# Routing kernel: ranking and scatters moved ahead, weight fetches behind them, plain gathers into six buffers behind the last row load

## The chip, the cores and the metric

One core of a Trainium2 chip runs the whole program. The metric is device microseconds for one execution, the median of several runs. Engines are named as the profile names them: PE (TensorE), ACT (ScalarE), DVE (VectorE), POOL (GpSimd), and SP, which only issues transfers.

## The reference, cut to what matters

```python
x = x + ga * attention(layernorm(x) * (1 + ca) + sa)       # B=2, T=1024, D=128, 16 heads of 8
h = layernorm(x) * (1 + cb) + sb
xt = h.reshape(n, d)
shared = relu(xt @ sW1 + sb1) @ sW2 + sb2
probs = softmax(xt @ router_W + router_b)                  # 15 experts
top_p, top_i = top_k(probs, 3);  cw[n, top_i] = top_p
y = einsum(relu(einsum(xt, eW1) + eb1), eW2) + eb2         # every expert
x = x + gb * (shared + einsum('ned,ne->nd', y, cw))
```

## The kernel before, in words

The 2 x 1024 tokens are four quarters ("stages" 0 to 3, 512 tokens each). Attention comes first: 171 units, in each of which PE makes scores (L1536), ACT takes exponentials (L831) and PE sums (L1631). Every two sections (a section is 32 blocks) the sums leave PSUM: DVE copies them (`evacuate`, L1136) and later takes their transpose (`take_turn`). Beside the units, each engine has a written-out list of side work, keyed by unit number (`ROUTE`, `RANK_UNIT`, `RANKING`, `BIASES_UNIT`, `SPLIT_W2`, `SPLIT_W1`). PE does a side transpose when it comes to that unit; ACT likewise does its exponentials of logits; DVE has no clock of its own: it runs down its list and stops only at an operation that waits for something.

The feed-forward part treats the quarters in two ways.

**Sorted quarters (0 and 1).** Each of the 1024 tokens goes to three experts. Once the choices of both quarters are known, PE counts ranks (`rank` side work) and DVE works out, in the eight functions of `RANKING`, the line of every token copy in a sorted list (the sixth, `lines`, signals `line_ok`; the eighth signals `et_ok`, the expert of each tile). POOL then scatters the token rows to `xs_d` in DRAM: 3 rounds (k = 0, 1, 2) of 8 indirect transfers (L755), and each round waits until the one before has landed. POOL's list is strictly in order; ahead of the scatters stand three calls of `root_guess` (L677), one for each of the quarters 0, 1 and 2, and each waits for DVE's variance of that quarter (L975, at the first unit of `ROUTE[p]`). The sorted list has 38 tiles of 128 tokens in 10 groups of 4. SP fetches, per tile, the expert number into a register (L563) and then its two weight matrices (L564, 128 KB), per group the token rows (`tile_rows`, L570; seven buffers, so rows 7, 8 and 9 follow the first stores), and later stores the results to `ys_d` (`tile_store`, L575). For a group PE transposes (L1670), multiplies up (L1681) and down (L1691); ACT writes inputs (L878) and outputs (L887); DVE the hidden layer (L1389). This tile stage has steps s = 0 to 11. `TAIL_SIDE` puts between them the routing work of quarter 3. At the end POOL gathers the results: 24 indirect transfers (L769, and L766 which add into the same buffer).

**Dense quarters (2 and 3).** All 15 experts and the shared layer run over all tokens: 32 jobs, 16 for each quarter. A job is three up matmuls, a gating by DVE with the expert's weights row (`gate_hidden`, L1372), a relu by ACT (L860), the low part by DVE (`low_part`, L1380) and three down matmuls (L1733 to L1736). The weight rows of a quarter are written to `cw_d` (`routing`, L580) and come back spread over the partitions (`row_chunk`, L591, 4 experts each, four chunks for a quarter). In job 22 of DVE's list stands `stage_sum(0)`, which waits for the gathers of quarter 0; `stage_sum(1)` comes after the last job. Then two transposes, two additions and the last stores.

Of the kernel before, what the change touches and what calls it, by code (L numbers as in the profile page):

```python
# [5 lines left out]
F32 = mybir.dt.float32  # L6
# [3 lines left out]
ALU = mybir.AluOpType  # L10
# [3 lines left out]
B, T, D = 2, 1024, 128  # L14
# [3 lines left out]
E, K = 15, 3  # L18
# [5 lines left out]
NG = H // G  # L24
GF = G * HD
CH = 512
# [16 lines left out]
CHUNK = 4  # L43
# [38 lines left out]
BIAS_UNIT = 18  # L82
SECOND_UNIT = 27
GATEROW_UNIT = 74
ROUTE = ((47, 50, 54, 59, 62), (91, 94, 98, 103, 106), (131, 134, 138, 143, 146))
# [19 lines left out]
SIDE = {}  # L105
for _u, _use in side_units():
    SIDE.setdefault(_u, []).append(_use)
TAIL_SIDE = {0: [("turn", PAIRS - 1, 0, 0)], 3: [("back", 0, 0, 0)], 5: [("back", 1, 0, 0), ("h2T", LAST, 0, 0)],
             7: [("logit", LAST, 0, 0)]}
JOB_SIDE = {5: [("cwT", LAST, 0, 0)], EXPERTS + LAG + 1: [("back", SORTED, 0, 0)]}  # L110
# [17 lines left out]
def gated_jobs(g):  # L128
    return g + 1 - shared_jobs(g)
# [20 lines left out]
def adaln_block(nc, x, ipw, router_w, router_b, sw1, sb1, sw2, sb2, ew1, eb1, ew2, eb2, cvec, wmod, out,  # L150
                force_exact=False):
    ctx = ExitStack()
    with ctx:  # L153
# [6 lines left out]
        def sem(name):  # L160
            return ctx.enter_context(nc.semaphore(name))
# [84 lines left out]
        def as_words(tile):  # L246
            return tile[:].bitcast(F32).rearrange("p s t -> p (s t)")
# [23 lines left out]
        yacc = [QQ[k][:, 0:CH].bitcast(F32).rearrange("p (c d) -> p c d", d=D) for k in range(SORTED)]  # L271
# [96 lines left out]
        rows_ld = [sem(f"rows_ld{j}") for j in range(CHUNKS)]  # L368
        tri_ok = sem("tri_ok")
        zero_ok = sem("zero_ok")  # L370
        zero_wr = sem("zero_wr")
# [58 lines left out]
        def over_classes(row, n=C):  # L430
            return row.unsqueeze(1).broadcast_to((128, n, row.shape[-1]))
# [31 lines left out]
        def twice(tile):  # L463
            return as_f32(tile).unsqueeze(1).broadcast_to((128, 2, CH))

        def row_buffer(k):
            return as_words(KK[k % NG]).rearrange("p (k t) -> p k t", t=CH)

        @block.sync
        def _(sp):  # L470
# [107 lines left out]
            def routing(p):  # L578
                sp.wait_ge(taken, USE["cwT", SORTED + p, 0, 0])
                sp.dma_start(cw_d[p], cwT[:, SORTED + p]).then_inc(cw_wr[p], 16)  # L580

            def row_chunk(k):

                p, j = k // CHUNKS, k % CHUNKS
                lo, hi = CHUNK * j, min(E, CHUNK * (j + 1))
# [5 lines left out]
                sp.dma_start(row_buffer(k)[:, 0:hi - lo], cw_d[p:p + 1, lo:hi].broadcast_to((128, hi - lo, CH))  # L591
                             ).then_inc(rows_ld[j], 16)

            sp.wait_ge(et_ok, 1)
            sp.wait_ge(wcat_wr, 32)
            for g in range(4):
                tile_weights(g)
            sp.wait_ge(scat, 16 * TOKENS * K)
            for g in range(XRING):
                tile_rows(g)  # L600
            for g in (4, 5, 8):
                tile_weights(g)
            routing(0)
            for g in (6, 7, 9):
                tile_weights(g)
            for g in range(GROUPS):
# [9 lines left out]
            def store(p):  # L616
                sp.dma_start(tokens(out, p), att[p][:]).then_inc(out_wr, 16)

            sp.wait_ge(sum_ok[0], 1)
            store(0)  # L620
            sp.wait_ge(taken, USE["back", SORTED, 0, 0])
            store(SORTED)
            sp.wait_ge(sum_ok[1], 1)
            store(1)
            for k, c in enumerate(END_PARTS):
# [22 lines left out]
        def _(pool):  # L648
# [90 lines left out]
            def line_of(i, k):  # L739
                return bass.IndirectOffsetOnAxis(ap=line[:, 0, K * i + k:K * i + k + 1].bitcast(U32), axis=0)  # L740
# [16 lines left out]
            root_guess(0, QC)  # L757
            for k in range(YRING):
                pool.wait_ge(y_wr[k], 16 * len(range(k, GROUPS, YRING)))
            for k in range(K):  # L760
                for s in range(SORTED):
                    if k:
                        pool.wait_ge(gath[s], 16 * QC * k)
                    for i in range(QC * s, QC * (s + 1)):
                        if k:
                            p.indirect_dma_start(yacc[s][:, i % QC], None, ys_d, line_of(i, k), compute_op=ALU.add  # L766
                                                 ).then_inc(gath[s], 16)
                        else:
                            p.indirect_dma_start(yacc[s][:, i % QC], None, ys_d, line_of(i, k)).then_inc(gath[s], 16)  # L769

        @block.scalar
        def _(act):
# [126 lines left out]
            for s in range(GROUPS + 2):  # L899
                if s < GROUPS:  # L900
                    tile_inputs(s)
                if s in (1, 3):
                    shared_hidden(s // 2)
                if s in (2, 4):
                    gated_sum(s // 2 - 1)
                if s == 5:
# [3 lines left out]
                if s == 8:  # L910
                    exp_logits(LAST)
                if s >= 2:
                    tile_outputs(s - 2)
# [12 lines left out]
        def _(dve):  # L926
# [268 lines left out]
            def probabilities(p):  # L1195
                dve.wait_ge(lexp, p + 1)
                link(v.tensor_reduce(lred[:, 1], l1, AX.X, ALU.add))
                link(v.reciprocal(lred[:, 2], lred[:, 1]))
                link(v.tensor_tensor(l0, l1, over_experts(lred[:, 2]), ALU.mult))
                for c in range(QC):  # L1200
                    last = v.max(top[:, c], l0[:, c])
                link(last)

            def best_experts():
                for c in range(QC):
                    last = v.max_index(topi[:, c], top[:, c], l0[:, c])
                link(last)
                link(v.tensor_copy(topf[:], topi[:]))
# [149 lines left out]

            def row_of(p, e):
                k = CHUNKS * p + e // CHUNK  # L1360
                dve.wait_ge(rows_ld[k % CHUNKS], 16 * (p + 1))
                return row_buffer(k)[:, e % CHUNK]

            def gate_hidden(g):

# [25 lines left out]
                last.then_inc(hid_ok, 1)  # L1391

            evacuate(PAIRS - 1)
            for s in range(GROUPS + 1):
                if s:
                    tile_hidden(s - 1)
                for use in TAIL_SIDE.get(s, []):
                    if use[0] == "h2T":
                        dve.wait_ge(taken, USE[use])
                        split_rows(LAST)  # L1400
                    else:
                        takers[use[0]](use)
                if s == 1:
                    second_moments(LAST)
                if s == 2:
                    link(inverse_root(0, QC, link))
                if s == 3:
                    normal_rows(LAST)
                if s == 8:
                    probabilities(LAST)  # L1410
                if s == 9:
                    best_experts()
            weights(LAST)

            def stage_sum(p):
                dve.wait_ge(gath[p], 16 * QC * K)
                part = xT[0].rearrange("p (c d) -> p c d", d=D)
                link(v.tensor_tensor(part, yacc[p], over_classes(gaterow, QC), ALU.mult))
                a = att[p][:]
                v.tensor_tensor(a, a, part, ALU.add).then_inc(sum_ok[p], 1)  # L1420
                dve.wait_ge(sum_ok[p], 1)

            for g in range(JOBS + 1):
                if g < JOBS and g % EXPERTS:
                    gate_hidden(g)
                if g and (g - 1) % EXPERTS not in PLAIN:
                    low_part(g - 1)
                for use in JOB_SIDE.get(g, []):
                    takers[use[0]](use)
                if g == EXPERTS + LAG + 3:  # L1430
                    stage_sum(0)
            stage_sum(1)
            for k, c in enumerate(END_PARTS):
                dve.wait_ge(end_mm, k + 1)
# [394 lines left out]
```

## Time and profile before

| | us |
|---|---|
| median of 3 runs (365.57 to 368.73) | 367.84 |
| the profiled execution, its own time | 369.53 |
| its span, first to last instruction | 368.0 |
| PE busy / ACT busy / DVE busy | 320.1 / 286.5 / 161.8 |
| POOL busy | 93.6 |

Times in the rows below are us from the start of the span. A stretch of the profile has a stage with a limit of its own: ACT's exponentials until 262, then the tile stage, then the 32 jobs; idle time in brackets stands before an instruction and names what ended it. "SPq" is a transfer issued by SP's queue.

### The profile page before, as it was taken

The numbers are of one execution on the slowest core, as the hardware profiler recorded it, in microseconds if no ns is written. First come the engines' busy times: TensorE is split into PE (matmuls) and PEld (weight loads), VectorE is DVE, ScalarE is ACT, GpSimd is POOL, SyncE is SP. The second block draws the span as 40 slices with busy tenths as digits, with TensorE's granted clock in tenths as the row PEclk, the third lists the DMA queues.
The fourth block names the chain that finished last, engine by engine and source line by source line (L and its number), as shares of the span: only waits on it lengthen the run. The fifth ranks groups of instructions, "written<-read, shape, count | busy, mean of one in ns | idle before, by whom it ended". The sixth has DMA issues, their size and how long they took to land. (4 is left out here: it accounts for less than half of the span.)

```text
span 368.0 us, 6501 instructions
## 1 busy us (share of the span) xinstructions
PE 320.1 (87%) x2355; PEld 143.7 (39%) x2355; DVE 161.8 (44%) x504; ACT 286.5 (78%) x284; POOL 93.6 (25%) x105
## 2 busy tenths in 40 slices
PE   3888899999899999899999799898999699996291
PEld 2542222222332322232322233232477677764270
DVE  7894014333342400514722674010364488861582
ACT  2779989999999999999999989999665564431241
POOL 3892000621000000100000136763010003888800
PEclk9999989999999999999999999999999999999586
DMA  7688999333000499910000005423744996742401
GB/s 215 238 325 275 280 373 317 97 111 149 2 3 0 164 290 378 372 30 2 0 2 0 3 14 149 129 85 89 234 113 124 319 381 227 281 110 36 94 9 62
DMA packets 39556, 55.94 MB, mean 152 GB/s; under 512 B 3872, under 2 KB 22850, under 8 KB 38752
## 3 DMA queue, kind: packets, MB, share of 16 engines
q1 hardware_dynamic: 35756, 51.92, 42.5%
q0 software_dynamic: 3328, 3.16, 4.1%
q10 hardware_dynamic: 436, 0.39, 0.4%
q8 instruction: 21, 0.34, 0.4%
q14 instruction: 15, 0.12, 0.1%
HBM read 34.92 MB, written 22.51 MB: 156 GB/s over the span
## 5 line engine op out<-in xcount | busy, mean ns | idle before, releaser
L831 ACT ACTIVATE prob<-slot 128x1536 f32<-128x1536 f32 x171 | 233.9, 1497 | 9.7 <-PE slot L1536 9.1
L1631 PE MATMUL acc<-prob,val 128*18 128x512 f32 x1024 | 137.2, 609 | 2.9 <-DVE oT L1136 1.9
L1536 PE MATMUL slot<-QQ,KK 32*128 32x512 f32 (+1 forms) x768 | 92.9, 410 | 10.4 <-ACT prob L831 8.1
L1536 PEld LDWEIGHTS slot<-QQ,KK 32*128 32x128 f32 x768 | 44.0, 187 | 129.7 <-ACT prob L831 94.0
L677 POOL TENSOR_TENSOR rstd<-rstd,power 128x4 f32<-128x4 f32 (+1 forms) x6 | 7.4, 1240 | 186.4 <-DVE rstd L975 186.4
L860 ACT ACTIVATE ghi<-prob 128x512 fp32r<-128x512 f32 x26 | 16.3, 632 | 33.6 <-DVE prob L1372 33.6
L1136 DVE COPY oT<-acc 128x512 f32<-128x512 f32 x8 | 5.5, 692 | 63.4 <-PE acc L1631 63.4
L1631 PEld LDWEIGHTS acc<-prob,val 128*18 128x18 f32 x1024 | 17.5, 96 | 31.9 <-issue 29.1
L766 POOL DMA_INDIRECT QQ<-ys_d,line x16 | 26.4, 1652 | 4.9 <-issue 4.9
L1372 DVE SCALAR_TENSOR_TENSOR prob<-slot,bcol,KK 128x512 f32<-128x512 f32 x30 | 22.4, 749 | 7.1 <-PE slot L1711 6.7
L755 POOL DMA_INDIRECT xs_d<-xtok,line x24 | 23.4, 973 | 7.3 <-issue 6.4
L769 POOL DMA_INDIRECT QQ<-ys_d,line x8 | 8.4, 1044 | 40.0 <-DMA ys_d<-prob 37.9
L1380 DVE SCALAR_TENSOR_TENSOR glo<-prob,ghi 128x512 fp32r<-128x512 f32 x26 | 17.8, 683 | 0.9 <-ACT ghi L860 0.6
L1709 PE MATMUL slot<-h2hi,w1h 128*128 128x512 f32 x32 | 15.8, 494 | 0.0
L887 ACT ACTIVATE prob<-slot,rows 128x128 f32<-128x128 f32 x38 | 10.9, 368 | 5.0 <-DMA ys_d<-prob 2.6
L1389 DVE TENSOR_SCALAR prob<-slot,b1t 128x128 f32<-128x128 f32 x38 | 10.7, 344 | 8.7 <-PE slot L1681 8.5
L1733 PE MATMUL slot<-ghi,w2h 128*128 128x512 f32 x13 | 5.8, 443 | 9.8 <-ACT ghi L860 9.8
L1710 PE MATMUL slot<-h2lo,w1h 128*128 128x512 f32 x32 | 13.1, 410 | 0.0
L1711 PE MATMUL slot<-h2hi,w1l 128*128 128x512 f32 x32 | 12.9, 403 | 0.0
L878 ACT ACTIVATE prob<-slot,modF,cb 128x512 f32<-128x512 f32 (+1 forms) x10 | 7.7, 765 | 4.2 <-PE slot L1670 4.1
L1143 DVE RECIPROCAL rden<-spare 128x32 f32<-128x32 f32 x8 | 2.9, 358 | 18.3 <-PE spare L1489 18.3
L1088 DVE TENSOR_SCALAR xtok<-spare,caf,modF 128x512 f32<-128x512 f32 x4 | 3.2, 810 | 12.7 <-PE spare L1489 11.7
(277 smaller groups left out, 341.3 us busy)
## 6 DMA issues: line engine op xcount, KB each, us to landing
KK<-cw_d SPq DMA_DIRECT2D x6, 1024.0 KB, 7.4
KK<-wcat SPq DMA_DIRECT2D x32, 128.0 KB, 2.2
KK<-kd SPq DMA_DIRECT2D x14, 256.0 KB, 5.9
QQ<-qd SPq DMA_DIRECT2D x14, 256.0 KB, 6.2
KK<-kw SPq DMA_DIRECT2D x14, 256.0 KB, 6.8
xs_d<-ffT SPq DMA_DIRECT2D x1, 2580.0 KB, 15.1
rows<-xs_d SPq DMA_DIRECT2D x10, 258.0 KB, 4.2
ys_d<-prob SPq DMA_DIRECT2D x10, 256.0 KB, 6.8
```

The costliest lines, as they stand in the source:

```text
L755: p.indirect_dma_start(xs_d, line_of(i, k), xtok[i // QC][:, at:at + ROW], None).then_inc(scat, 16)
L766: p.indirect_dma_start(yacc[s][:, i % QC], None, ys_d, line_of(i, k), compute_op=ALU.add).then_inc(gath[s], 16)
L831: nc.scalar.activation(ring[:, at:at + n * CH], slot[u % 2][:, 0:n * CH], ACT.Exp, scale=SCALE).then_inc(exp_done, 1)
L860: nc.scalar.activation(ghi[:, split_jobs(g) % SPLIT_RING], buf, ACT.Relu).then_inc(hi_ok, 1)
L887: last = nc.scalar.activation(yrow[g % YRING][:, j * D:(j + 1) * D], ybank[g % 2][:, j * D:(j + 1) * D], ACT.Copy, scale=xg[g % XRING][:, ...
L1372: v.scalar_tensor_tensor(gated[g % GRING], up_bank[g % UPS], bcol[:, e:e + 1], row_of(p, e), ALU.add, ALU.mult).then_inc(gat_ok, 1)
L1380: v.scalar_tensor_tensor(glo[:, k], gated[g % GRING], 0.0, as_f32(ghi[:, k]), ALU.max, ALU.subtract).then_inc(lo_ok, 1)
L1536: return mm(dst, KK[n][r, s, c * M:(c + 1) * M], QQ[n][r, lo:hi], start=True, stop=True, tile_position=(32 * q, 0))
L1631: last = mm(acc[32 * q:32 * q + 2 * HV], val[:, b, n // 2, c, q, HV * odd:HV * odd + 2 * HV], prob[:, (G * cl + q) % RING], start=c == 0 a ...
L1709: mm(dst, w1h[:, e], hi[:], start=True, stop=False)
L1710: mm(dst, w1h[:, e], lo[:], start=False, stop=False)
L1711: mm(dst, w1l[:, e], hi[:], start=False, stop=True).then_inc(up_mm, 1)
```

## The change

Seven edits, none of them to the arithmetic:

1. `SPLIT_W2`/`SPLIT_W1`, `RANK_UNIT`, `RANKING` and `BIASES_UNIT` move to earlier units (ranking from units 126 to 140 to units 110 to 121); `ROUTE[2]`, the routing of quarter 2, moves 12 units later (131 to 143).
2. SP waits for all the scatters before the weights of groups 0 to 3 (before: after them). The weights of group 8 come after `routing(0)`.
3. In the tile stage the h2T and logit work of quarter 3 move one step earlier, and its choice and weights too; `cwT` of quarter 3 moves from job 5 to the end of the tile stage (step 11).
4. The second quarter's row chunks (4 to 7) get buffers of their own (`rows`, QQ 2 and 3, the space of `val`) and wait for the end of the tile stage, no longer for the gated jobs.
5. POOL waits for all eight row chunks before it gathers. All 24 gathers are plain copies into six buffers, all of quarter 0 first, then all of quarter 1, with no waits between.
6. DVE adds three results (`three_results`, two additions more for each quarter) at jobs 24 and 30; `stage_sum(0)` at job 25.
7. `store(SORTED)` goes ahead of `store(0)`.

```diff
-ROUTE = (..., (131, 134, 138, 143, 146))
-RANK_UNIT, BIASES_UNIT = 126, 142
-RANKING = (127, 128, 130, 132, 133, 135, 136, 140)
-SPLIT_W2, SPLIT_W1 = 111, 121
+ROUTE = (..., (143, 146, 150, 155, 158))
+RANK_UNIT, BIASES_UNIT = 110, 126
+RANKING = (111, 112, 113, 115, 116, 117, 119, 121)
+SPLIT_W2, SPLIT_W1 = 76, 82
...
+TAIL_SIDE = {0: [("turn", PAIRS - 1, 0, 0)], 3: [("back", 0, 0, 0)], 4: [("h2T", LAST, 0, 0)], 5: [("back", 1, 0, 0)],
+             6: [("logit", LAST, 0, 0)], GROUPS + 1: [("cwT", LAST, 0, 0)]}
+JOB_SIDE = {EXPERTS + LAG + 1: [("back", SORTED, 0, 0)]}
...
                 if p == 0:
                     sp.wait_ge(td_mm, 2 * (j + 1))
                 else:
-                    sp.wait_ge(gat_ok, gated_jobs(min(E, CHUNK * (j + 1))))
+                    sp.wait_ge(y_ok, GROUPS)
+                    sp.wait_ge(pv_done, CLASSES)
...
+            sp.wait_ge(scat, 16 * TOKENS * K)
             for g in range(4):
                 tile_weights(g)
-            sp.wait_ge(scat, 16 * TOKENS * K)
             for g in range(XRING):
                 tile_rows(g)
-            for g in (4, 5, 8):
+            for g in (4, 5):
                 tile_weights(g)
             routing(0)
+            tile_weights(8)
...
-            for k in range(K):
-                for s in range(SORTED):
-                    if k:
-                        pool.wait_ge(gath[s], 16 * QC * k)
+            for k in range(DENSE * CHUNKS):
+                pool.wait_ge(rows_ld[k], 16 * len(row_buffers(k)))
+            pool.wait_ge(pv_done, CLASSES)
+            for s in range(SORTED):
+                for k in range(K):
                     for i in range(QC * s, QC * (s + 1)):
-                        if k:
-                            ... compute_op=ALU.add ...
+                        p.indirect_dma_start(yacc[s][k][:, i % QC], None, ys_d, line_of(i, k)).then_inc(gath[s], 16)
...
+            def three_results(p):
+                dve.wait_ge(gath[p], 16 * QC * K)
+                if p:
+                    dve.wait_ge(sum_ok[p - 1], 1)
+                link(v.tensor_tensor(part, yacc[p][0], yacc[p][1], ALU.add))
+                link(v.tensor_tensor(part, part, yacc[p][2], ALU.add))
...
-                if g == EXPERTS + LAG + 3:
+                if g == EXPERTS + 8:
+                    three_results(0)
+                if g == EXPERTS + 9:
                     stage_sum(0)
+                if g == EXPERTS + 14:
+                    three_results(1)
             stage_sum(1)
```

## Rows read from the trace of the kernel before

**Rows 1.** The page: the chain that ended last, shares of the span by engine

```profile
POOL 13%; DMA 8%; issue 7%; SPq 7%; PE 4%; DVE 1%; ACT 1%; POOLq 1%; DVEq 0%; ACTq 0%
```

**Rows 2.** The chain in order of time: start us, us, what (scatters, gathers)

```profile
238.90 2.99 DMA xs_d<-xtok,line
...
251.39 2.29 DMA xs_d<-xtok,line
...
340.65 3.35 DMA QQ<-ys_d,line
```

**Rows 3.** Timeline of POOL: start, length, instruction, count, idle time before it

```profile
208.62 1.01 POOL L677 TENSOR_TENSOR rstd<-rstd,power 128x4 f32<-128x4 f32 x1 [55.54 <-DVE rstd L975]
...
217.56 1.27 POOL L755 DMA_INDIRECT xs_d<-xtok,line  x1 [0.31 <-POOL xtok L749]
219.14 0.96 POOL L755 DMA_INDIRECT xs_d<-xtok,line  x1 [0.30 <-issue]
...
311.12 0.95 POOL L769 DMA_INDIRECT QQ<-ys_d,line  x1 [0.30 <-issue]
...
317.76 1.23 POOL L769 DMA_INDIRECT QQ<-ys_d,line  x1 [0.30 <-issue]
...
336.95 1.55 POOL L766 DMA_INDIRECT QQ<-ys_d,line  x1 [0.30 <-issue]
```

**Rows 4.** Timeline of SP's queue, same columns

```profile
133.28 0.32 SPq L527 DMA_DIRECT2D KK<-kw  x1
...
253.70 4.34 SPq L570 DMA_DIRECT2D rows<-xs_d  x7
...
262.13 4.76 SPq L564 DMA_DIRECT2D KK<-wcat  x5
...
283.75 0.43 SPq L575 DMA_DIRECT2D ys_d<-prob  x1
...
306.97 0.37 SPq L580 DMA_DIRECT2D cw_d<-cwT  x1
308.51 12.41 SPq L591 DMA_DIRECT2D KK<-cw_d  x4
...
361.06 0.81 SPq L627 DMA_DIRECT2D out<-att  x2
```

**Rows 5.** Timeline of DVE, same columns

```profile
144.65 0.69 DVE L1136 COPY oT<-acc 128x512 f32<-128x512 f32 x1 [17.19 <-PE acc L1631]
...
184.21 2.36 DVE L1329 TENSOR_TENSOR w1l<-rows,w1h 128x1024 fp32r<-128x1024 f32 x2
...
206.53 0.17 DVE L1262 TENSOR_TENSOR tcount<-tcount 128x15 f32<-128x15 f32 x1
...
216.23 0.18 DVE L1285 TENSOR_TENSOR line<-line 128x24 int32<-128x24 int32 x1
...
299.05 0.74 DVE L1372 SCALAR_TENSOR_TENSOR prob<-slot,bcol,KK 128x512 f32<-128x512 f32 x1
...
344.03 0.69 DVE L1418 TENSOR_TENSOR prob<-QQ,vtmp 128x512 f32<-128x512 f32 x1 [11.24 <-DMA QQ<-ys_d,line]
...
356.59 0.75 DVE L1372 SCALAR_TENSOR_TENSOR prob<-slot,bcol,KK 128x512 f32<-128x512 f32 x1 [0.21 <-PE slot L1711]
```

**Rows 6.** Timeline of PE, same columns

```profile
284.12 1.06 PE L1691 MATMUL slot<-KK,prob 128*128 128x128 f32 x8
288.32 0.66 PE L1670 MATMUL slot<-ident,rows 128*128 128x128 f32 x4 [3.14 <-DMA rows<-xs_d]
...
346.95 0.79 PE L1733 MATMUL slot<-ghi,w2h 128*128 128x512 f32 x1 [9.79 <-ACT ghi L860]
```

**Rows 7.** Windows of PE: from:to, length, PE busy (count), granted clock, DMA, GB/s

```profile
341.00:342.00 1.00, 0.00 (x0) 0.76 0.55 66
...
351.00:352.00 1.00, 1.00 (x4) 0.62 0.55 66
```

**Rows 8.** A window of DVE, same columns with DVE's busy time

```profile
312.00:314.00 2.00, 1.74 (x3) 1.00 1.01 404
```

More of the change, by code:

```diff
@@ L84 @@
 GATEROW_UNIT = 74
-ROUTE = ((47, 50, 54, 59, 62), (91, 94, 98, 103, 106), (131, 134, 138, 143, 146))
-RANK_UNIT, BIASES_UNIT = 126, 142
-RANKING = (127, 128, 130, 132, 133, 135, 136, 140)
-SPLIT_W2, SPLIT_W1 = 111, 121
+ROUTE = ((47, 50, 54, 59, 62), (91, 94, 98, 103, 106), (143, 146, 150, 155, 158))
+RANK_UNIT, BIASES_UNIT = 110, 126
+RANKING = (111, 112, 113, 115, 116, 117, 119, 121)
+SPLIT_W2, SPLIT_W1 = 76, 82
 def side_units():
@@ L107 @@
     SIDE.setdefault(_u, []).append(_use)
-TAIL_SIDE = {0: [("turn", PAIRS - 1, 0, 0)], 3: [("back", 0, 0, 0)], 5: [("back", 1, 0, 0), ("h2T", LAST, 0, 0)],
-             7: [("logit", LAST, 0, 0)]}
-JOB_SIDE = {5: [("cwT", LAST, 0, 0)], EXPERTS + LAG + 1: [("back", SORTED, 0, 0)]}
+TAIL_SIDE = {0: [("turn", PAIRS - 1, 0, 0)], 3: [("back", 0, 0, 0)], 4: [("h2T", LAST, 0, 0)], 5: [("back", 1, 0, 0)],
+             6: [("logit", LAST, 0, 0)], GROUPS + 1: [("cwT", LAST, 0, 0)]}
+JOB_SIDE = {EXPERTS + LAG + 1: [("back", SORTED, 0, 0)]}
 END_PARTS = (slice(0, QC // 2), slice(QC // 2, QC))
@@ L270, in adaln_block @@
         yrow = [prob[:, k] for k in (10, 11, 4, 5)]
-        yacc = [QQ[k][:, 0:CH].bitcast(F32).rearrange("p (c d) -> p c d", d=D) for k in range(SORTED)]
+        vspace = val[:].rearrange("p b n c q e -> p (b n c q e)")
+        yacc = [[QQ[k][:, CH * j:CH * (j + 1)].bitcast(F32).rearrange("p (c d) -> p c d", d=D) for j in range(2)]
+                + [vspace[:, CH * k:CH * (k + 1)].rearrange("p (c d) -> p c d", d=D)] for k in range(SORTED)]
         gaterow = vtmp[:].rearrange("p k c f -> p (k c f)")[:, 0:D]
@@ L367, in adaln_block @@
         cw_wr = [sem(f"cw_wr{p}") for p in range(DENSE)]
-        rows_ld = [sem(f"rows_ld{j}") for j in range(CHUNKS)]
+        rows_ld = [sem(f"rows_ld{j}") for j in range(DENSE * CHUNKS)]
         tri_ok = sem("tri_ok")
@@ L464, in twice, with row_buffers @@
             return as_f32(tile).unsqueeze(1).broadcast_to((128, 2, CH))
-        def row_buffer(k):
-            return as_words(KK[k % NG]).rearrange("p (k t) -> p k t", t=CH)
+        def row_buffers(k):
+            lo, hi = CHUNK * (k % CHUNKS), min(E, CHUNK * (k % CHUNKS + 1))
+            if k < CHUNKS:
+                return [(lo, hi, as_words(KK[k]).rearrange("p (k t) -> p k t", t=CH)[:, 0:hi - lo])]
+            if k < CHUNKS + 2:
+                return [(lo, hi, rows[:, k - CHUNKS])]
+            if k == CHUNKS + 2:
+                return [(lo + 2 * i, lo + 2 * i + 2, QQ[2 + i][:].bitcast(F32).rearrange("p (k t) -> p k t", t=CH))
+                        for i in range(2)]
+            return [(lo, hi, vspace[:, SORTED * CH:(SORTED + hi - lo) * CH].rearrange("p (k t) -> p k t", t=CH))]
         @block.sync
@@ L589, in row_chunk @@
                 else:
-                    sp.wait_ge(gat_ok, gated_jobs(min(E, CHUNK * (j + 1))))
-                sp.dma_start(row_buffer(k)[:, 0:hi - lo], cw_d[p:p + 1, lo:hi].broadcast_to((128, hi - lo, CH))
-                             ).then_inc(rows_ld[j], 16)
+                    sp.wait_ge(y_ok, GROUPS)
+                    sp.wait_ge(pv_done, CLASSES)
+                for lo, hi, buf in row_buffers(k):
+                    sp.dma_start(buf, cw_d[p:p + 1, lo:hi].broadcast_to((128, hi - lo, CH))).then_inc(rows_ld[k], 16)
             sp.wait_ge(et_ok, 1)
             sp.wait_ge(wcat_wr, 32)
+            sp.wait_ge(scat, 16 * TOKENS * K)
             for g in range(4):
                 tile_weights(g)
-            sp.wait_ge(scat, 16 * TOKENS * K)
             for g in range(XRING):
                 tile_rows(g)
-            for g in (4, 5, 8):
+            for g in (4, 5):
                 tile_weights(g)
             routing(0)
+            tile_weights(8)
             for g in (6, 7, 9):
@@ L617, in store @@
                 sp.dma_start(tokens(out, p), att[p][:]).then_inc(out_wr, 16)
+            sp.wait_ge(taken, USE["back", SORTED, 0, 0])
+            store(SORTED)
             sp.wait_ge(sum_ok[0], 1)
             store(0)
-            sp.wait_ge(taken, USE["back", SORTED, 0, 0])
-            store(SORTED)
             sp.wait_ge(sum_ok[1], 1)
@@ L905, in _ @@
                     gated_sum(s // 2 - 1)
-                if s == 5:
+                if s == 4:
                     act.wait_ge(side_mm, USE["h2T", LAST, 0, 0])
@@ L909, in _ @@
                                          ).then_inc(taken, 1)
-                if s == 8:
+                if s == 7:
                     exp_logits(LAST)
@@ L1360, in row_of @@
                 k = CHUNKS * p + e // CHUNK
-                dve.wait_ge(rows_ld[k % CHUNKS], 16 * (p + 1))
-                return row_buffer(k)[:, e % CHUNK]
+                dve.wait_ge(rows_ld[k], 16 * len(row_buffers(k)))
+                for lo, hi, buf in row_buffers(k):
+                    if lo <= e < hi:
+                        return buf[:, e - lo]
             def gate_hidden(g):
@@ L1393, in _ @@
             evacuate(PAIRS - 1)
-            for s in range(GROUPS + 1):
-                if s:
+            for s in range(GROUPS + 2):
+                if 1 <= s <= GROUPS:
                     tile_hidden(s - 1)
@@ L1408, in _ @@
                     normal_rows(LAST)
+                if s == 7:
+                    probabilities(LAST)
                 if s == 8:
-                    probabilities(LAST)
+                    best_experts()
                 if s == 9:
-                    best_experts()
-            weights(LAST)
+                    weights(LAST)
+            part = xT[0].rearrange("p (c d) -> p c d", d=D)
+            def three_results(p):
[4 more added lines that the diff above has]
+                link(v.tensor_tensor(part, part, yacc[p][2], ALU.add))
             def stage_sum(p):
-                dve.wait_ge(gath[p], 16 * QC * K)
-                part = xT[0].rearrange("p (c d) -> p c d", d=D)
-                link(v.tensor_tensor(part, yacc[p], over_classes(gaterow, QC), ALU.mult))
+                link(v.tensor_tensor(part, part, over_classes(gaterow, QC), ALU.mult))
                 a = att[p][:]
                 v.tensor_tensor(a, a, part, ALU.add).then_inc(sum_ok[p], 1)
-                dve.wait_ge(sum_ok[p], 1)
             for g in range(JOBS + 1):
```

5 lines of the change are left out of this document (removed).

## The prediction

> **What bounds the kernel now.** I read the chain of waits first: its largest shares are POOL, DMA, issue and SP's queue, not PE or ACT, although those are busy 87% and 78% of the span [rows 1]. In order of time the chain runs through the third quarter's variance, 24 scatters, SP's issues, and 24 gathers. Then I read each engine's timeline, for what is late and why.
>
> *Scatters.* They begin at 217.56 [rows 3], right after `lines` at 216.23 [rows 5]. They end at 253.7 (251.39 + 2.29 [rows 2]). One costs 0.96 + 0.30 us on POOL [rows 3].
> *SP.* At 253.70 the rows of seven groups are issued, then 22 weight fetches, then the first result store at 283.75 [rows 4]: 30.05 us in all. A fetch costs 1.10 us of issue: five take 4.76 from the first start to the last end, four periods and 0.35 [rows 4]. The rows of group 7 go out right behind that store, and PE idles from 285.2 until they land at 288.32 [rows 6].
> *Jobs.* DVE's first gate is at 299.05; in job 22 it waits 11.24 us for quarter 0's last gather [rows 5], while PE idles 9.79 us [rows 6]. The last gate is at 356.59 [rows 5], the last stores at 361.06 [rows 4], the span ends at 368.0.
>
> So there are two places to gain: the SP queue between scatters and first store, and the 11.24 us stall. The question for the change is what it does to both.
>
> **The change part by part.**
>
> *Earlier splits and ranking.* DVE has no unit clock, so a moved item costs only if it stands before something that is needed. The splits at units 76 to 86 wait for the second batch's writes, which have landed by 133.28, when SP issues a load behind them [rows 4]. Two of their four subtractions took 2.36 [rows 5]; with the two casts the six instructions take 7.2 us, so they end near 140.5. DVE was idle for 17.19 us until 144.65 [rows 5], so 4 us of cover are left and I cost this at nothing. If the writes landed 4 us later, the evacuation and the exponentials behind it would slip by what is over. Ranking now ends near 190, in idle time of DVE.
>
> *When the scatters start.* `line_ok` is no longer what holds them. POOL's list has the third `root_guess` ahead of them, and it waits for quarter 2's variance. That is now at unit 143, but DVE runs there straight from the turn at unit 130, with nothing between that waits. So it comes when it came before, less 0.5 for the ranking piece that began at 206.53 [rows 5] and is gone. The guess took 1.01 from 208.62, where DVE's L975 released it [rows 3]; it now begins at 208.1, POOL is free at 209.1, its two copies and their start take 1.1, and the first scatter is at 210.2. That is 7.4 us earlier, not the 26 us that the moved ranking suggests. Without SP traffic each round should land as the third did, 2.29 against 2.99 for the second [rows 2]: 0.7 less there and about half that in the first, 1.1 in all. The scatters end at 253.7 - 7.4 - 1.1 = 245.2.
>
> *What follows them on SP.* Before, 16 fetches were done ahead of that point. Now they stand behind it: 16 x 1.10 = 17.6 us. The rest of the queue is unchanged, 30.05. First store at 245.2 + 17.6 + 30.05 = 292.9, **9.1 us later** than 283.75. What is queued behind the fetches is all of SP's list: rows 0 (issued at 262.8, landing some 3 to 4 us later, so PE starts the tile stage near 266.5 and not at 262.8), rows 7 to 9, every store and row chunk. The first delay is hidden by the second: PE has then caught up by step 6 in any case, near 289, and idles until rows 7 land at 288.32 + 9.1 = 297.4.
>
> *The clock.* That idle time grows from 3.1 to about 8.5 us. In the stall before, PE went idle at 337.16 (346.95 - 9.79 [rows 6]) and the granted clock fell from 2.4 to 1.2 GHz inside the window 341 to 342; it came back inside 351 to 352, after 4.6 us of work [rows 7]. By that, PE runs the first 4.6 us after 297.4 at half speed and loses up to 2.3 us. I take 1.5, since part of a tile step is ACT and DVE; bounds 0 and 2.3.
> The Trainium skill, "TensorE: Matmul & The Clock Gate", section "What's actually happening", says that the default state is throttled and that activity releases it. By that rule the tile stage's last steps start cold, as I have taken it; if it did not hold here, the sum would be 1.5 lower. The trace agrees in the one long idle stretch that it has.
>
> *Before the first job.* `cwT` of quarter 3 stands now between the last tile's down matmuls and DVE's first gate: PE's four transposes and a copy of 0.67, about +1.4 on the gate. It was in job 5, where PE was the slower engine (by the timelines a job is 1.40 us of PE and 1.35 of DVE), so nothing comes back for it. First gate: 299.05 + 9.1 + 1.5 + 1.4 = 311.1.
>
> *Row loads and gathers.* `routing(1)` goes out with the end of the tile stage, at about 311.2; before it was at 306.97 and the first chunk followed at 308.51 [rows 4], 1.54 later. So the chunks are issued from 312.7. They hold 15 x 128 x 2 KB = 3.93 MB, which at 404 GB/s [rows 8] is 9.7 us; 1.5 for the first bytes and about 2 for what chunk 3 and the stores have left in the engines: landed at 325.9, first gather at **326.2** (before 308.5). A plain gather took 0.95 to 1.23 [rows 3], an adding one 1.55. The plain ones average 1.04 with row loads beside them and 0.96 without; I take 0.96, since the loads are over: period 1.26, and 1.53 as the other end. Quarter 0 lands at 326.2 + 11 x 1.26 + 0.96 + 1.8 = 342.8 (1.8 is 3.35 less the 1.55 of the instruction [rows 2, 3]). Quarter 1 lands at 326.2 + 23 x 1.26 + 2.76 = 358.0.
>
> *DVE and PE in the jobs.* From 299.05 to 356.59 are 57.5 us; less the 9.8 PE stall and 2.3 for its half-speed stretch, 45.4 are left for the same work. DVE reaches job 24 near 346, after quarter 0 has landed: the 11.24 us stall is gone. The added sums of jobs 24 and 25 are 2.8 us of DVE in one place, mostly covered by the three jobs that PE is ahead; I charge 0.5. Without a further wait the last gate would be at 311.1 + 45.4 + 0.5 + 1.4 (`three_results(1)` in job 30) = 358.4. With quarter 1 landing at 358.0 the two additions end at 359.4, and the last gate is there: **a new wait of about 1 us in job 30**. That is 2.8 after 356.59; everything behind is unchanged, so the span becomes 370.8.
>
> *Sum.* +9.1 SP queue, +1.5 clock, +1.4 `cwT`, +0.5 and +1.4 sums, +1.0 new wait, -9.8 and -2.3 for the old stall and its cold stretch: **+2.8 us**. The sum is against the span of 368.0 (own time 369.53, 1.7 above the median). On the median of 367.84 it gives **370.6**.
>
> **The rivals.**
>
> *Faster: the scatters do start with the ranking.* If POOL were not held by the third variance, they would begin near 189 and end near 224. The fetches would wait for freed sections, and end about 11 us after the last exponential (10 fetches), near 272; the first store would be 12 us earlier than before, the first gate near 292, the last gate near 345, and the time about 355. For it: the ranking is moved by 16 units. Against it: POOL's 55.54 us of idle time before L677, which ended on DVE's variance, directly ahead of the scatters [rows 3]. It decides if the first scatter is before 200. Chance 0.06.
>
> *A little faster: SP's shift is smaller.* If a fetch cost 0.85 us instead of 1.10, or if the tail of the tile stage caught up, the first gate would move by 5 us or less, and the end by -2 to -4: 365. Nothing in the rows shows another pace, but the 0.45 us between register load and issue is not explained. Chance 0.15.
>
> *Slower: gathers beside a busy DVE.* At 1.53 us instead of 1.26 they end 6.2 us later: 376.8. For it: one of the eight plain gathers took 1.23 [rows 3]. Against it: the others that ran in the jobs took mostly 0.95 to 1.1. The Trainium skill, "SBUF — State Buffer", section "Who interferes with whom", says that DVE in a two-port mode and GpSimd lock each other out fully; the jobs' DVE instructions are scalar-tensor-tensor forms, which it does not list. No row here shows such a lock. Chance 0.15.
>
> *Much slower: DVE gets to quarter 2's variance only at the time of unit 143.* Then the scatters start near 227, and all ends 17 us later still: 387. Against it: no item between units 130 and 143 waits. Chance 0.04.
>
> **How the numbers follow.** The forecast has 0.6, with its own range of 368 to 373.5 (clock 0 to 2.3, backlog 0 to 3, gathers 1.26 to 1.35). The range of 80% takes in most of the two near rivals: 365.0 to 376.0. A measurement here tells 1%, 3.7 us, from no change; the upper bound of "same" is 371.5, inside my own range. Faster 0.13, same 0.50, slower 0.37.
>
> **What would show it.** First scatter at 210.2 and last landed at 245.2; first result store at 292.9; PE idle for 8 us before group 7's rows, with the clock at 1.2 GHz behind them; first gate at 311.1; first gather at 326.2; no DVE wait in job 24 and a short one in job 30. The prediction is wrong if the first store is not 7 to 11 us later than before, or if the wait in job 30 is over 4 us.

## The result: slower by 2.3%, and the profile after

The changed kernel takes 375.89 us in the median of 10 runs (374.28 to 378.76), the kernel before 368.09 in 10 runs beside it: ratio 1.0229, 95% interval 1.0193 to 1.0264 (the two medians divide to 1.021). The profiled execution took 379.31 with a span of 377.8, so it is 3.4 us above its median, where that of before is 1.4 above its own. Differences of spans between these two traces are about 2 us larger than those of the medians.

POOL's timeline of the changed kernel (start, length, instruction, idle time before it) answers to [rows 3]:

```profile
207.77 1.01 POOL L689 TENSOR_TENSOR rstd<-rstd,power 128x4 f32<-128x4 f32 x1 [55.08 <-DVE rstd L984]
...
209.37 1.26 POOL L767 DMA_INDIRECT xs_d<-xtok,line  x1 [0.31 <-POOL xtok L761]
...
242.85 0.96 POOL L767 DMA_INDIRECT xs_d<-xtok,line  x1 [0.30 <-issue]
...
332.47 1.05 POOL L778 DMA_INDIRECT QQ<-ys_d,line  x1 [56.57 <-DMA val<-cw_d]
...
362.35 0.95 POOL L778 DMA_INDIRECT val<-ys_d,line  x1 [0.30 <-issue]
```

The first scatter is at 209.37, right behind the third root guess, although the lines were ready at 187.8. The first gather is at 332.47, 24 us later than before, and it was released by a row chunk (`val<-cw_d`). SP's queue answers to [rows 4]:

```profile
246.05 17.44 SPq L575 DMA_DIRECT2D KK<-wcat  x16
263.53 3.28 SPq L581 DMA_DIRECT2D rows<-xs_d  x7
...
292.36 0.43 SPq L586 DMA_DIRECT2D ys_d<-prob  x1
...
309.02 0.61 SPq L603 DMA_DIRECT2D KK<-cw_d  x1
309.94 0.41 SPq L586 DMA_DIRECT2D ys_d<-prob  x1
310.44 0.84 SPq L591 DMA_DIRECT2D cw_d<-cwT  x1
318.21 0.81 SPq L603 DMA_DIRECT2D rows<-cw_d  x2
```

Sixteen fetches take 17.4 us behind the scatters, and the first result store moves from 283.75 to 292.36. The last two of these rows hold what I had not priced: between the small write of the routing weights and the first chunk that needs it lie 7.8 us, where they were 1.54 before. The chain that ended last shows it as two pieces (start, length, what):

```profile
310.44 7.76 DMA cw_d<-cwT
...
320.34 11.21 DMA val<-cw_d
```

PE and DVE, for [rows 6] and [rows 5]:

```profile
296.72 1.12 PE L1692 MATMUL slot<-ident,rows 128*128 128x128 f32 x4 [6.37 <-DMA rows<-xs_d]
```

```profile
310.44 1.41 DVE L1383 SCALAR_TENSOR_TENSOR prob<-slot,bcol,KK 128x512 f32<-128x512 f32 x2
...
349.50 0.69 DVE L1433 TENSOR_TENSOR prob<-QQ 128x512 f32<-128x512 f32 x1 [4.03 <-DMA val<-ys_d,line]
...
364.88 0.69 DVE L1433 TENSOR_TENSOR prob<-QQ 128x512 f32<-128x512 f32 x1 [5.23 <-DMA val<-ys_d,line]
...
366.33 0.75 DVE L1383 SCALAR_TENSOR_TENSOR prob<-slot,bcol,val 128x512 f32<-128x512 f32 x1
```

The first gate comes at 310.44 (before 299.05). The one wait of 11.24 us has become two, 4.03 in job 24 and 5.23 in job 30, so most of it is still there. The windows of PE (from:to, length, busy, granted clock, DMA share, GB/s) answer to [rows 7]:

```profile
290.00:293.00 3.00, 0.35 (x4) 0.78 0.35 110
293.00:296.00 3.00, 0.00 (x0) 0.50 0.78 205
296.00:299.00 3.00, 2.28 (x11) 0.50 1.07 381
299.00:302.00 3.00, 3.00 (x16) 0.52 0.98 333
302.00:305.00 3.00, 3.00 (x29) 1.00 1.06 431
```

PE was idle from 290.35 until group 7's rows landed (6.37 us), the granted clock fell to 1.2 GHz inside that stretch and was back at 2.4 GHz near 302, 5 us after work began again. The start of the tile stage has a second such stretch: PE was idle from 261.26 to 266.60, and the granted clock was 0.50 from 266 to 270 and 0.71 in the mean from 270 to 272.

```profile
266.60 1.08 PE L1692 MATMUL slot<-ident,rows 128*128 128x128 f32 x4 [5.34 <-DMA rows<-xs_d]
```

### The profile page after: what moved, and what is told of

It reads as the page before. It is cut to its first block, busy times and chain, and to the rows that moved or that the text cites. A ratio compares the mean times of both kernels' runs of the same rounds, so it can differ in the third digit from the quotient of the medians.

```text
span 377.8 us, 6507 instructions
## 1 busy us (share of the span) xinstructions
PE 325.9 (86%) x2355; PEld 148.5 (39%) x2355; DVE 164.8 (44%) x508; ACT 286.4 (76%) x284; POOL 82.5 (22%) x105
## 4 chain that ended last, share of the span: by engine, by line
PE 33%; issue 16%; ACT 13%; DVE 11%; DMA 9%; SPq 8%; POOL 7%; ACTq 1%; POOLq 0%; DVEq 0%
PE acc L1653 16%; ACT prob L840 12%; PE slot L1558 10%; POOL QQ L778 4%; SPq L574 3%; DMA val<-cw_d 3%; SPq L575 3%; DMA cw_d<-cwT 2%; PE spare L1511 2%; POOL val L778 2%; PE slot L1713 1%; DMA KK<-kw 1%; DVE oT L1145 1%; DMA kw<-w1l 1%; PE slot L1703 1%
## 5 line engine op out<-in xcount | busy, mean ns | idle before, releaser
L1653 PEld LDWEIGHTS acc<-prob,val 128*18 128x18 f32 x1024 | 17.5, 96 | 32.1 <-issue 29.5
L778 POOL DMA_INDIRECT QQ<-ys_d,line x16 | 16.2, 1010 | 61.1 <-DMA val<-cw_d 56.6
L1692 PE MATMUL slot<-ident,rows 128*128 128x128 f32 x38 | 7.7, 336 | 11.7 <-DMA rows<-xs_d 11.7
L1400 DVE TENSOR_SCALAR prob<-slot,b1t 128x128 f32<-128x128 f32 x38 | 10.7, 343 | 13.0 <-PE slot L1703 11.1
L1758 PE MATMUL slot<-glo,w2h 128*128 128x512 f32 x13 | 6.3, 485 | 9.7 <-DVE glo L1391 9.7
L1383 DVE SCALAR_TENSOR_TENSOR prob<-slot,bcol,KK 128x512 f32<-128x512 f32 x15 | 11.2, 750 | 2.2 <-PE slot L1733 1.7
L1692 PEld LDWEIGHTS slot<-ident,rows 128*128 128x128 f32 x38 | 5.8, 176 | 13.2 <-issue 6.8
```

Of the source, the lines that this page charges most:

```text
L778: p.indirect_dma_start(yacc[s][k][:, i % QC], None, ys_d, line_of(i, k)).then_inc(gath[s], 16)
L1653: last = mm(acc[32 * q:32 * q + 2 * HV], val[:, b, n // 2, c, q, HV * odd:HV * odd + 2 * HV], prob[:, (G * cl + q) % RING], start=c == 0 a ...
L1692: last = nc.tensor.transpose(tbank[g % 2][:, j * M:(j + 1) * M], xg[g % XRING][:, ROW * j:ROW * j + D], ident[:])
```

## The experiments

Four questions: what the gathers' wait for row chunks costs; why the small write is slow; what the order of the fetches costs; and what holds the scatters. Unless said otherwise each kernel is the changed one with the edit shown. Times are medians of 4 to 10 runs; the kernel before took 366.8 to 367.9 beside them. The changed kernel itself was not run beside them, so a difference from 375.89 compares runs of different times. Clock times ("at 317.49") are those of one profiled execution each, and these differ by a few us before the tile stage even begins: the last evacuation is at 261.39 in the changed kernel, at 259.07 to 260.11 in e1 to e5.

**e1: the gathers do not wait for row chunks.**

```diff
-            for k in range(DENSE * CHUNKS):
-                pool.wait_ge(rows_ld[k], 16 * len(row_buffers(k)))
             pool.wait_ge(pv_done, CLASSES)
```

> Changed kernel without POOL's wait for the eight row chunks; the gathers wait only for the ten result stores. Theory: in the changed kernel the end is set by the first gather at 332.5, and that by the row loads; jobs and tile stage are not touched. Then the first gather comes when the last store has landed, near 317, quarter 0 lands near 334, quarter 1 near 350 (24 periods of 1.26 to 1.4 us beside the row loads), both waits of DVE in jobs 24 and 30 are gone, and the end is that of the jobs themselves: last gate near 357 instead of 366.3, time about 8 to 9 us below the changed kernel, near 367. Rival: the gathers disturb the row loads (or these them), so that DVE waits for rows in job 17 or for quarter 1 as before; then the time stays within 3 us of the changed kernel.

Measured 366.76 us, 9.1 below the changed kernel; against before 0.9997 (0.9961 to 1.0033). Its POOL timeline:

```profile
317.49 1.10 POOL L776 DMA_INDIRECT QQ<-ys_d,line  x1 [42.13 <-DMA ys_d<-prob]
```

The first gather is 15 us earlier. DVE waits for no gather any more, and the last stores are issued at 360.90 against 371.70. The first gate is where it was (310.02). So in the changed kernel this wait set the end, and without it the whole change comes out at no difference. The 24 gathers start 1.39 us apart beside the row loads, 1.30 in the changed kernel, where they run behind them: the wait bought 2 us of gather time for 15 us of delay.

**e2: the small write from ACT's queue.**

```diff
-            routing(1)
...
+                if g == 1:
+                    act.wait_ge(taken, USE["cwT", LAST, 0, 0])
+                    act.dma_start(cw_d[1], cwT[:, LAST]).then_inc(cw_wr[1], 16)
```

> Changed kernel, but the small write of the second quarter's routing weights (30 KB) is issued by ACT's queue and not by SP's, right after its data is ready. In the changed kernel it took 7.8 us to land, before the change 1.5. Theory (it stands in SP's rings behind chunk 3 and the last stores): from another ring it lands in 2 to 3 us, the second row chunks are issued 5 us earlier, their landing is then paced by the bytes in flight, and the first gather moves from 332.5 to 327 to 329; time 3 to 5 us below the changed kernel. Rival (all 16 engines are simply full, whatever the ring): the write lands as late as before, 7 to 8 us, and the time does not move.

Measured 375.18 us (1.0262 of before, 1.0144 to 1.0381), which these runs do not tell from 375.89. ACT's issue and SP's next chunk in its timelines:

```profile
307.68 0.36 ACTq L925 DMA_DIRECT2D cw_d<-cwT  x1
```

```profile
313.85 0.80 SPq L603 DMA_DIRECT2D rows<-cw_d  x2
```

The write still took 6.1 us. With the write on SP's queue behind the same transfers it took 6.4 to 7.8 us in six traces (7.8 changed kernel, 6.9 e1, 6.4 e3, 7.2 e4, 6.5 e8 and e9), so ACT's queue gains between 0.3 and 1.7 us. A queue of its own does not get the write past the bytes in flight. The first gather came at 326.73, 19.0 us after the write was issued; in the changed kernel it is 22.0, in e3 and e4, on SP's queue, 19.7 and 20.9.

**e5: row chunk 3 behind the small write.**

```diff
-                if g and g % 2 == 0:
+                if g and g % 2 == 0 and g < 8:
                     row_chunk(g // 2 - 1)
             routing(1)
-            for k in range(CHUNKS, DENSE * CHUNKS):
+            for k in range(CHUNKS - 1, DENSE * CHUNKS):
```

> Changed kernel, but row chunk 3 of the first dense quarter (0.79 MB, for job 13 on) is issued behind the small routing write and no longer ahead of it. Theory (the write's 7.8 us are the bytes that stand before it in all 16 engines, chunk 3 the largest part of them): it lands in 3 to 5 us; the first gather, which still waits for all bytes, moves from 332.5 to 328 to 330 and the time falls by 2 to 4 us, to 372 to 374. Rival (the write is slow by itself when it follows the stores, or the order of the bytes does not matter since all have to land): no earlier first gather, time 375 to 377.

Measured 377.20 us (1.0270 of before, 1.0180 to 1.0360): no gain. Its SP timeline:

```profile
310.34 0.60 SPq L591 DMA_DIRECT2D cw_d<-cwT  x1
...
315.53 0.80 SPq L603 DMA_DIRECT2D rows<-cw_d  x2
```

The write landed in 5.2 us, less than in any trace with chunk 3 ahead of it, as the first half of the theory said, but the first gather came at 331.32, only 1.2 us earlier. It waits for all row chunks in any order, and chunk 3 now had to follow. The theory holds for the write and falls for the time.

**e3: the fetches ahead of the scatters' end again.**

```diff
-            sp.wait_ge(scat, 16 * TOKENS * K)
             for g in range(4):
                 tile_weights(g)
+            sp.wait_ge(scat, 16 * TOKENS * K)
```

> Changed kernel with one edit undone: the 16 weight fetches of groups 0 to 3 stand ahead of SP's wait for the scatters again. Theory (16 fetches of 1.10 us are 17.4 us of SP's queue that now stand behind the scatters): first result store at about 276 instead of 292.4, tile stage from 262 on without the idle stretch and the slow clock, first gate at 296 to 297 instead of 310.4, and all behind it 14 us earlier: time 361 to 363, below both kernels. Rival (the fetches disturb the scatters, the stated reason for the order): the scatters end 10 us or more later than 245.4 and the gain is under 5 us.

Measured 360.11 us, 15.8 below the changed kernel; the ratio to before is 0.9841 (0.9735 to 0.9948). Rows of its SP and DVE timelines:

```profile
273.37 0.43 SPq L586 DMA_DIRECT2D ys_d<-prob  x1
```

```profile
292.91 1.41 DVE L1383 SCALAR_TENSOR_TENSOR prob<-slot,bcol,KK 128x512 f32<-128x512 f32 x2
```

The first store is 19 us earlier, the first gate 17.5. The fetches did disturb the scatters, by little: between the first scatter and the point where SP goes on lie 36.6 us (207.93 to 244.57), and 35.9 in the changed kernel (209.37 to 245.3, where SP loads the register of its first fetch). The first round landed 1 us later than there. PE no longer idles before the rows of group 7, and the granted clock is 1.00 from 258 to 300:

```profile
281.67 0.64 PE L1692 MATMUL slot<-ident,rows 128*128 128x128 f32 x4
```

**e4: the third root guess behind the second scatter round.**

```diff
-            for _ in range(LAST):
+            for _ in range(SORTED):
                 root_guess(0, QC)
...
                     p.indirect_dma_start(xs_d, line_of(i, k), xtok[i // QC][:, at:at + ROW], None).then_inc(scat, 16)
+                if k == 1:
+                    root_guess(0, QC)
```

> Changed kernel; only POOL's order is changed: the third root guess stands behind the second scatter round and no longer ahead of the first, the fetches stay behind the scatters. Theory (POOL's list, not the ranking, holds the scatters): first scatter near 189 instead of 209.4, last landed near 225, fetches 2 and 3 paced by freed sections near 232, first result store near 271 to 273, first gate at 296 to 297, time 361 to 363. Rival (something else holds them, or DVE, which waits 4 us longer for that guess, holds up the exponentials): first scatter at 205 or later, or ACT loses as much as SP gains; then the time stays at 373 or more.

Measured 360.11 us (0.9794 of before, 0.9690 to 0.9898). The first rows of its POOL timeline that differ:

```profile
186.74 0.70 POOL L761 COPY xtok<-wk 128x4 f32<-128x4 f32 x2 [35.26 <-DVE line L1296]
187.76 1.26 POOL L767 DMA_INDIRECT xs_d<-xtok,line  x1 [0.31 <-POOL xtok L761]
```

Now it is `line` that releases the scatters, 21.6 us earlier than in the changed kernel. POOL's list held them, as the first step of the prediction said. The first gate is at 293.15, the same as in e3: from here on the tile stage is paced by its own engines, and it does not matter by which way SP's queue came ahead. The wait for the row chunks still stands in both, and DVE still waits for gathers, 1.42 and 5.38 us in e3, 3.67 and 5.43 in e4.

**e6: the kernel before, with the six buffers and the added sums only** (gathers wait for the stores, row chunks and routing as before).

> Kernel before with only the plain gathers into six buffers and the four added sums (jobs 24, 25, 30); the gathers wait for the result stores and not for row chunks; ranking, SP order, row buffers and routing work as before. Theory (the 11.24 us stall is the adding gathers and their order by rounds, and its removal is worth all of it): first gather at 308.5 as before, quarter 0 lands near 325, quarter 1 near 342, no DVE wait in jobs 24 and 30; last gate at 345 to 346 instead of 356.6; time 356 to 358 against 368. Rival (DVE is near its limit in the jobs, so the four sums and gathers beside DVE take most of it back): 362 or more.

Measured 358.89 us, 0.9773 of before (0.9694 to 0.9853), 7.9 below the 366.81 beside it; I had expected 10 to 12, from 368. The last gate is at 345.80, inside the 345 to 346 of the expectation: the two profiled executions do differ by 11.1 us, but that of before (369.53) is itself 2.7 above the median beside e6. Rows of its DVE timeline:

```profile
344.34 0.69 DVE L1418 TENSOR_TENSOR prob<-QQ 128x512 f32<-128x512 f32 x1 [0.78 <-DMA val<-ys_d,line]
```

The wait in job 24 is gone and 0.78 us are left in job 30. Twenty-four gathers, 1.40 us apart, just fit into the jobs when they start with the last store.

**e7: the kernel before, with the new unit numbers only** (edit 1 of the change).

> Kernel before with only the unit numbers changed (earlier splits and ranking, routing of quarter 2 later); fetches of groups 0 to 3 stay ahead of the scatters' end, gathers are the old ones. Theory (the scatters end 8 us earlier, so SP's queue is 8 us ahead, but the adding gathers stay the end's bound): first result store near 275, first gate near 292, last result store landed near 300 to 301, quarter 0's last gather at 336 to 337 instead of 344.0; time 360 to 362. Rival (the gathers start as late as before because stores and row chunks are paced by something else): 366 to 368.

Measured 361.52 us, 0.9857 of before (0.9792 to 0.9923). First gate at 291.89; DVE still waits 9.35 us for quarter 0:

```profile
334.96 0.69 DVE L1418 TENSOR_TENSOR prob<-QQ,vtmp 128x512 f32<-128x512 f32 x1 [9.35 <-DMA QQ<-ys_d,line]
```

**e8, e9: what the parts give together.** e8 is the changed kernel with the edits of e1, e3 and e4, e9 with those of e1 and e3.

> Changed kernel with three edits together: fetches of groups 0 to 3 ahead of the scatter wait, the third root guess behind the second scatter round, and the gathers without the wait for row chunks. Theory (the parts add up until the jobs themselves are the bound): first gate near 293, no wait of DVE for gathers, last gate at 338 to 340, time 350 to 353, below every kernel so far. Rival (gathers beside row loads and stores in a denser stretch make a new wait): 355 or more.

> Changed kernel with two edits: fetches of groups 0 to 3 ahead of the scatter wait, and the gathers without the wait for row chunks; POOL's root guess stays ahead of the scatters. Theory (from 262 on the tile stage is paced by its own engines as soon as SP's queue is 14 us ahead, so the start of the scatters at 186 or at 207 makes no difference): the same as with the root guess late, 350 to 352. Rival (the earlier scatters carry part of that kernel's gain): 354 or more.

Measured 350.98 us for e8 (350.92 to 351.08; 0.9568 of before, 0.9504 to 0.9631) and 350.85 for e9 (350.79 to 350.98; 0.9551, 0.9500 to 0.9602). No DVE wait for a gather is left in either. The two times are the same, so the root guess, which e9 leaves where it was, carries nothing of the gain. They beat before by 4.3% and 4.5%, and the changed kernel by 6.6% and 6.7%. Their runs lie within 0.2 us, where those of before and of the changed kernel spread over 4 to 7. First and last gate of e9:

```profile
292.02 1.41 DVE L1381 SCALAR_TENSOR_TENSOR prob<-slot,bcol,KK 128x512 f32<-128x512 f32 x2
...
338.30 0.75 DVE L1381 SCALAR_TENSOR_TENSOR prob<-slot,bcol,val 128x512 f32<-128x512 f32 x1
```

**e10: e8 with `cwT` in job 5 again.**

> The kernel of 350.98 us (fetches ahead, root guess late, gathers free) with the routing weights of quarter 3 taken in job 5 again and not at the end of the tile stage. Theory (its four transposes and the copy stand ahead of the first gate and cost 1.4 us there; in job 5 PE hides DVE's copy): first gate 1.2 to 1.5 us earlier, last row chunk still landed before job 17 needs its first one, time 349.5 to 350.2. Rival (the copy costs as much in the jobs, or the later chunks hold up job 17): 351 or more.

Measured 351.46 us (350.59 to 355.0): no gain. Counted from the last evacuation (259.33 in e8, 263.17 here), e8 has its first gate after 33.03 us and begins its last two additions after 83.22; here it is 31.43 and 83.20. So the gate is 1.6 us earlier and the end is not. Its SP queue also gives the price of the small write with nearly idle DMA engines (a share of 0.12 to 0.15 from 302 to 304):

```profile
302.62 0.37 SPq L591 DMA_DIRECT2D cw_d<-cwT  x1
304.16 0.81 SPq L603 DMA_DIRECT2D rows<-cw_d  x2
```

1.54 us, to the hundredth as in [rows 4].

## Why the prediction was wrong, point by point

The forecast of 370.6 us stood 5.3 below the time, and its likeliest case, no measurable change, did not come (slower had 0.37); the measured time lies just inside the range's upper end. Of its own two signs of being wrong one came: the wait in job 30 is over 4 us (5.23). Its steps:

- *Splits and ranking cost nothing*: right. The splits ended at 140.5 (their last instruction began at 138.12 and took 2.36), 3.8 us ahead of the evacuation.
- *The third variance holds the scatters*: right. 209.37 against 210.2 forecast; e4 shows the cause. The two rivals on this step (scatters before 200, or near 227) fell. The first rival's price fell too: e4 makes its condition true, and the first gate comes at 293.15 (292 in the rival), but the time is 360.11 and not 355, since the wait for the row chunks stands there as well.
- *SP's queue, +9.1*: the mechanism was right, and the number has two small errors that nearly cancel. First store at 292.36 against 292.9, +8.6. SP goes on at 245.3 (245.2 forecast), but from there to the first rows (263.53) are 18.2 us, not 17.6; the rest of the queue is then 28.8, not 30.05. The 30.05 was a reading of one execution: in e6 and e7, with the same list, this stretch is 29.0, because the issue of the seven row loads took 3.2 us there and 4.34 in the trace of before. The rival of a smaller shift fell.
- *The clock, +1.5*: the mechanism was right, and the sum came out by luck. In e3, e9 and the changed kernel the work from group 7's transposes to the first gate is the same. It takes 11.2 us at full clock (281.67 to 292.91 in e3, 280.79 to 292.02 in e9) and 13.7 in the changed kernel (296.72 to 310.44). So the cold clock cost 2.5 us, above the bound of 2.3. Before, the stretch took 10.7. With `cwT` in job 5 (e10) it takes 9.6, so work worth 1.1 us has left it; the logit matmuls of quarter 3 (0.96 us of PE at 290.60 before) now stand ahead of group 7. I had counted nothing for that, and 2.5 less 1.1 is the 1.4 that looks like my 1.5. PE idled for 6.4 us and not 8.5. I had left out that the later start of the tile stage makes an idle stretch too: from 266.60 to near 271 PE ran at 1.2 GHz and reached the wait at 290.35 instead of 289. The rule of the Trainium skill, "TensorE: Matmul & The Clock Gate", section "What's actually happening", agrees with the trace here: after both idle stretches the granted clock is 0.50 and rises once PE works.
- *`cwT` before the first gate, +1.4*: the delay of the gate was right (1.6), its reach was not. I wrote that "nothing comes back for it"; e10 against e8 shows that all of it comes back by the end of the jobs, where no gather is waited for. In the changed kernel the small write hangs on it (the chain runs from the copy at 309.73 to the write at 310.44), so there it should count; that was not tried by itself.
- *"`routing(1)` ... 1.54 later"*: **this is the step that failed.** I took the write's time from a row of before where the DMA engines were nearly idle, and put it where they were full. It took 7.8 us, 6.2 more. I had counted a backlog, about 2 us, but against the row chunks and not against the write that they wait for, and it was too small: between 310 and 316 the engines moved about 1.9 MB, just under 5 us at the forecast's own 404 GB/s. They had drained when the write landed, so the chunks began on empty engines, and the 3 to 4 us in which these moved little are lost as well (the windows are in the last section). With more bytes ahead the write takes longer, with fewer less: 6.4 to 7.8 us on SP's queue in six traces, 5.2 when chunk 3 stands behind it (e5), 1.54 with nearly idle engines (before, e6, e7, e10). From the write's issue to the first gather the forecast has 15.0 us; the changed kernel has 22.0, and with the same wait e2, e3, e4 and e5 have 19.0, 19.7, 20.9 and 21.0. So the excess is 4 to 7 us, and the profiled execution of the changed kernel has the most. A changed kernel whose write goes out while the engines are idle was not tried.
- *The row chunks*: right by luck. From 318.21 to the last landing are 13.3 us, 13.2 forecast, but the forecast's 13.2 hold 2 us for the backlog, which was gone by then. The chunks alone took 2 us more than the 9.7 + 1.5 that I gave them.
- *Gathers*: period 1.30 instead of 1.26, 0.9 us over 23 periods. The 0.96 us that I gave a plain gather without row loads beside it stands in no gather row of before, where all eight ran beside row loads; it is the scatters' number, and the changed kernel's gathers of quarter 1 are mostly 0.96. The forecast's upper bound of 1.53 was never reached. The rival "gathers beside a busy DVE" fell: the period was the highest, 1.39 to 1.40, where row loads ran beside the gathers for part of the time (e1, e6; 1.38 in e8). What part of that DVE has was not separated.
- *The new wait in job 30, about 1 us*: its mechanism was right, its size 5.2, and there is one of 4.0 in job 24 that I said would not be there. Both follow from the late first gather: DVE was at job 24 at 345.5 (346 forecast), but quarter 0, forecast for 342.8, landed at 349.4. PE idled in them, the granted clock was 0.50 at 368 to 370, and the last gate to the last stores took 5.4 us instead of 4.5.

Added up: first gather 6.3 late, 0.6 more on quarter 1's landing, 0.9 for the clock at the end. That is 7.8 from the forecast last stores (363.9, which is the forecast last gate of 359.4 and 4.5 more) to the real ones (371.70). Behind them the span is 0.8 shorter than before (6.1 against 6.9), so the span is 7.0 above the forecast 370.8. The profiled execution is itself slow by 2 us more than that of before, which leaves 5.0; the median is off by 5.3, and 0.25 of that is the median of before, which was 367.84 when the forecast was made and is 368.09 here.

Seen from the parts, the change holds two gains and two losses. Against before, the earlier ranking alone is worth 5 us (e7), the six buffers alone 8 (e6), both with the old SP order and no wait 17 (e9). The 17 is 4 more than 5 and 8; e9 also holds the other edits (routing of quarter 3, buffers of the second row chunks, order of the stores), and what they add was not measured by itself. The fetches behind the scatters cost 16 in the changed kernel (e3), the wait for the row chunks 9 (e1); together they cost 25, 375.89 less 350.85, and turn the 17 into -8. That no SP transfer runs beside the scatters was worth about 1 us: the first round lands 1 us sooner than in e3, and all three rounds together take 35.9 to 36.7 us with the fetches behind them (changed kernel, e1, e2, e5) and 36.6 to 37.6 with the fetches ahead (e3, e7, e9).

## What to carry to other kernels

Price a small transfer by what is in flight where it will stand, not by a row where the engines were idle; above all if something large waits for it. When a term comes out right, check its parts: three terms here did so because two errors cancelled. Before making a long chain wait so that it runs undisturbed, compare the disturbance (0.1 us for each gather here) with the wait (15 us). And when work is made ready earlier, look on the consumer's in-order list for an item ahead of it that is not.

## What the runs showed of the hardware that was not expected

A 30 KB write issued from ACT's queue was held by the bytes of SP's queue (6.1 us) nearly as long as on SP's queue itself (6.4 to 7.8). The windows of the changed kernel show what it stood behind: the DMA engines are nearly full until 315.5 (in half-microsecond windows the share is 0.78 at 315.0 to 315.5 and 0.35 behind it), and they move little more until the write has landed at 318.2 and the first chunk is on its way.

```profile
310.00:312.00 2.00, 2.00 (x7) 1.00 0.88 244
312.00:314.00 2.00, 2.00 (x8) 1.00 1.04 422
314.00:316.00 2.00, 2.00 (x10) 1.00 0.78 308
316.00:318.00 2.00, 2.00 (x11) 1.00 0.11 45
318.00:320.00 2.00, 2.00 (x10) 1.00 0.41 70
```

The Trainium skill, "DMA: Bandwidth & Descriptors", section "Issuing engines are not separate DMA queues", says that transfers started by different engines run on the same DMA engines, and e2 agrees with it.

A second thing: the spread of the runs is 0.2 us in e8 and e9, four runs each, and 4 us and more in before and in the changed kernel. That the waits are gone does not explain it: e10 has none either and spreads over 4.4 us, and e7, with a wait of 9.35 us, over 0.9. One pair of profiled executions shows where the difference arises: that of e10 (355.0) is 3.9 us longer than that of e8 (351.08), and its last evacuation is already 3.8 us later (263.17 against 259.33), before any tile or job. Why was not tried.
